# 32 whole expert tiles and eight split tiles in place of 47 whole tiles in a routed two-layer block

### Which function is being tuned?

```python
x = layernorm(x + attention(x))                      # 8 x 256 tokens of 128 features
logits = x @ Wr + br                                 # 16 experts
topv, topi = top_k(softmax(logits), 2)
h = relu(einsum('bsd,edh->bseh', x, W1) + b1)        # 128 -> 512, per expert
y = einsum('bseh,ehm->bsem', h, W2) + b2             # 512 -> 128, per expert
x = layernorm(x + sum over the two experts of topv * y)
```

### What does the change do?

The loop is built for 32 whole tiles and eight steps of two half tiles. A half tile has 64 rows; the two halves of a step belong to different experts. An expert's last remainder of up to 64 rows becomes a half tile. In a split step the W1 product is done per half, with 64 columns moving, and the W2 product per half into the lower or the upper 64 partitions, the two alternating. The weights of the halves are copied by DMA from HBM into buffers that the attention part has left free, three loads of 256 KB for each split step, issued during steps 8 to 31. ScalarE no longer copies W1 for these steps. The second tables get more columns and more VectorE operations ahead of them; of the unused matmuls six stand ahead of the second tables and four behind. The diagonal gate matrices are built in steps 8 to 39, before in steps 12 to 43.

```diff
-Q = (TOK * K2 + E * (P - 1)) // P
+S = P // 2
+FULL = TOK * K2 // P
+Q = FULL + E // 2
+QC = FULL + E
...
-DIAG_FROM = 12
-IDLE = 9
+IDLE = (6, 4)
...
+        homes = [t[:, F * m:F * (m + 1)] for t in
+                 (z_sb[:, :, :].rearrange("p t d -> p (t d)"), v_sb[:, :, :].rearrange("p t d -> p (t d)"),
+                  neg_l[:, :, :].rearrange("p s w -> p (s w)"), h_sb[:, :, :].rearrange("p t d -> p (t d)"),
+                  ht_sb[:, :], h_beta[:, :, :].rearrange("p t d -> p (t d)")) for m in range(NT * D // F)]
+        w1_pair, w2_pair = (homes[0::3], homes[1::3]), homes[2::3]
...
-        def loop(engine, step, cuts=()):
-
-            full = Q // DEPTH
-            for q in range(QE):
-                step(q, q % DEPTH, q // DEPTH, 0)
-            bounds = (QE // DEPTH,) + tuple(cuts) + (full,)
-            for n, (lo, hi) in enumerate(zip(bounds, bounds[1:])):
-                if lo < hi:
-                    with engine.Fori(lo, hi) as i:
-                        for k in range(DEPTH):
-                            step(DEPTH * i + k, k, i, n)
-            for q in range(DEPTH * full, Q):
-                step(q, q % DEPTH, full, len(bounds) - 1)
-
         def known(q):
             return isinstance(q, int)
+
+        def pair(q):
+
+            return known(q) and q >= FULL
+
+        def column(q, u):
+
+            return FULL + 2 * (q - FULL) + u
+
+        def halves(u):
+            return slice(S * u, S * (u + 1))
+
+        def loop(engine, step):
+
+            for q in range(QE):
+                step(q, q % DEPTH, q // DEPTH)
+            with engine.Fori(QE // DEPTH, FULL // DEPTH - 1) as i:
+                for k in range(DEPTH):
+                    step(DEPTH * i + k, k, i)
+            for q in range(FULL - DEPTH, Q):
+                step(q, q % DEPTH, q // DEPTH)
...
+            def expert(q, u):
+                return sp.value_load(bank[0:1, column(q, u):column(q, u) + 1], min_val=0, max_val=E - 1)
+
+            def load_pair(m):
+
+                j, n = m // 3, m % 3
+                e = expert(FULL + j, min(n, 1))
+                if n < 2:
+                    sp.dma_start(w1_pair[n][j], w1[:, bass.ds(e * F, F)]).then_inc(pair_in[j], 16)
+                else:
+                    sp.dma_start(w2_pair[j], w2[:, bass.ds(e * F, F)]).then_inc(pair_in[j], 16)
...
+            for q in range(QE, FULL):
                 fetch(q, q % DEPTH)
+                load_pair(q - QE)
+            for q in range(FULL, Q):
+                at = [address(column(q, u)) for u in range(2)]
+                sp.wait_ge(xt_done, q - DEPTH + 1)
+                sp.wait_ge(dst_ready, q - DEPTH + 1)
+                for u in range(2):
+                    sp.dma_start(xg[halves(u), q % DEPTH, :],
+                                 x_rows[bass.ds(at[u], S), :]).then_inc(x_in[q % DEPTH], 16)
...
+                    if pair(q):
+                        for u in range(2):
+                            lo = (c % 2) * P + S * u
+                            ins = nc.scalar.activation(hid[:, k % 2, c, halves(u)], ps_h[1][:, lo:lo + S], ACT.Relu,
+                                                       bias=by_q[:, c, column(q, u):column(q, u) + 1])
+                    else:
+                        ins = nc.scalar.activation(hid[:, k % 2, c, :], ps_h[1][:, (c % 2) * P:(c % 2 + 1) * P],
+                                                   ACT.Relu, bias=by_q[:, c, bass.ds(q, 1)])
...
+                    nc.vector.scalar_tensor_tensor(junk_e[:, 1, :], views["half_floor"][0:E, :], cnt[:, 1:2],
+                                                   ones[0:E, 0:E], ALU.is_lt, ALU.mult, accum_out=ntl[:, 1:2])
+                    link(nc.vector.scalar_tensor_tensor(junk_e[:, 2, :], views["tile_floor"][0:E, :], cnt[:, 1:2],
+                                                        ones[0:E, 0:E], ALU.is_lt, ALU.mult, accum_out=ntl[:, 2:3]))
+                    nc.vector.tensor_tensor(rest[:, 1:2], ntl[:, 1:2], done[:, :], ALU.subtract)
+                    nc.vector.tensor_tensor(rest[:, 2:3], ntl[:, 2:3], ntl[:, 1:2], ALU.subtract).then_inc(ntl_ready, 1)
...
+                    nc.vector.tensor_scalar(half_at[:, 0:1], ntl[:, 1:2], float(P), None, ALU.mult)
+                    link(nc.vector.tensor_copy(offs[:, r, :], ps_table[r][0:E, 0:4]))
+                    nc.vector.tensor_scalar(twice[:, :], offs[:, r, 3:4], 2.0, -float(FULL - QE), ALU.mult, ALU.add)
+                    nc.vector.tensor_scalar(from_q[:, lo:hi], iota, offs[:, r, 0:1], None, ALU.is_ge)
+                    nc.vector.tensor_tensor(lead[:, r:r + 1], offs[:, r, 0:1], done[:, :], ALU.subtract)
+                    link(nc.vector.scalar_tensor_tensor(half_at[:, 1:2], half_at[:, 0:1], views["first_row"][0:E, :],
+                                                        rest[:, 2:3], ALU.add, ALU.mult))
+                    nc.vector.scalar_tensor_tensor(place[:, :], twice[:, :], offs[:, r, 3:4], offs[:, r, 2:3], ALU.max,
+                                                   ALU.add)
+                    nc.vector.scalar_tensor_tensor(full_hot[:, lo:hi], iota, offs[:, r, 1:2], from_q[:, lo:hi],
+                                                   ALU.is_lt, ALU.mult)
                     link(nc.vector.scalar_tensor_tensor(base_row[:, r:r + 1], lead[:, r:r + 1], -float(P),
                                                         views["first_row"][0:E, :], ALU.mult, ALU.add))
+                    at = views["place"][0:E, lo:hi]
+                    nc.vector.tensor_scalar(half_hot[:, 0, lo:hi], at, place[:, :], rest[:, 2:3], ALU.is_equal, ALU.mult)
+                    nc.vector.tensor_scalar(half_hot[:, 1, lo:hi], at, place[:, :], half_at[:, 1:2], ALU.is_equal,
+                                            ALU.mult)
+                    link(nc.vector.scalar_tensor_tensor(want[:, 0, lo:hi], views["tile_rows"][0:E, lo:hi],
+                                                        base_row[:, r:r + 1], full_hot[:, lo:hi], ALU.add, ALU.mult))
+                    nc.vector.tensor_tensor(hot[:, lo:hi], full_hot[:, lo:hi], half_hot[:, 0, lo:hi],
+                                            ALU.add).then_inc(hot_ready, 1)
...
+                if pair(q):
+                    for u in range(2):
+                        lo = c * P + S * u
+                        ins = nc.vector.tensor_scalar(hid[:, k % 2, c, halves(u)], ps_h[0][:, lo:lo + S],
+                                                      by_q[:, c, column(q, u):column(q, u) + 1], 0.0, ALU.add, ALU.max)
+                    ins.then_inc(relu_dve, 1)
...
+                    for u, e in enumerate(banks):
+                        ins = nc.vector.tensor_tensor(yo[halves(u), k, :], ps_y[k % 2][halves(u), 0:D],
+                                                      b2_sb[halves(u), bass.ds(e * D, D)], ALU.add)
+                    ins.then_inc(yo_ready, 1)
...
+                    nc.tensor.matmul(ps_table[r][0:E, 3:4], ones[0:E, 0:E], rest[:, 1:2], start=True, stop=True)
+                    nc.tensor.matmul(ps_table[r][0:E, 2:3], views["to_bank"][0:E, :], rest[:, 2:3], start=True, stop=True)
+                    nc.tensor.matmul(ps_table[r][0:E, 0:1], views["to_bank"][0:E, :], rest[:, 1:2], start=True, stop=True)
                 nc.tensor.matmul(ps_table[r][0:E, 1:2], views["upto_bank"][0:E, :], rest[:, r:r + 1], start=True,
...
+            def idle(n):
 
                 for _ in range(n):
-                    nc.tensor.matmul(bank[0:LANES, 0:LANES], ones_bf[:, 0:LANES], ones_bf[:, 0:LANES], start=True,
-                                     stop=True)
-
-            def lead_in(n):
-                pe.wait_ge(ones_ready, 1)
-                small(ps_sl, n)
+                    nc.tensor.matmul(ps_x[:, 0:P], ident, ident, start=True, stop=True)
...
-            rows(0); offsets(1); tables(1); rows(1)
+            rows(0); offsets(1); idle(IDLE[0]); tables(1); rows(1)
...
+                    pe.wait_ge(pair_in[q - FULL], 16 * 3)
...
+                        for u in range(2):
+                            lo = (c % 2) * P + S * u
+                            ins = nc.tensor.matmul(ps_h[half][:, lo:lo + S], w1_pair[u][q - FULL][:, c * P:(c + 1) * P],
+                                                   xt[:, k % 2, halves(u)], start=True, stop=True)
...
+                rows = halves(0) if pair(q) else slice(0, P)
                 for c in range(FC):
                     if c == FC // 2:
                         pe.wait_ge(relu_act, q + 1)
-                    ins = nc.tensor.matmul(ps_y[k % 2][:, 0:D], hid[:, k % 2, c, :],
+                    ins = nc.tensor.matmul(ps_y[k % 2][rows, 0:D], hid[:, k % 2, c, rows],
                                            w2_sb[:, bass.ds(e * F + c * P, P)], start=c == 0, stop=c == FC - 1)
+                    if pair(q):
+                        ins = nc.tensor.matmul(ps_y[k % 2][halves(1), 0:D], hid[:, k % 2, c, halves(1)],
```

(160 more changed lines are left out.)

22 lines of the change are left out of this document (10 added, 12 removed).

### What did one profiled run look like?

The page is one execution under the profiler, slowest core; times in us unless marked ns, Lnnn a source line. Parts: engine busy times, 40 slices in busy tenths (PEclk is TensorE's granted clock), DMA queues, the critical chain, the costliest instruction groups (busy, mean ns, idle before and its releaser), DMA issues.

```text
span 190.6 us, 4919 instructions
## 1 busy us (share of the span) xinstructions
PE 158.9 (83%) x1122; PEld 138.7 (73%) x1123; DVE 107.0 (56%) x548; ACT 103.0 (54%) x278; POOL 90.3 (47%) x100
## 2 busy tenths in 40 slices
PE   0988958997545669899999999999999999983950
PEld 0426438762435668899999999999999999943950
DVE  0233789767596551575656565756565656510482
ACT  2273486444622303446566878777878777520083
POOL 4059420762774766676464646454645454540000
PEclk9999995556655555999999999999999999999695
DMA  4699999992110113132222121222221221007614
GB/s 149 189 330 172 335 423 420 411 411 74 42 44 28 56 59 84 56 99 76 83 57 68 35 71 35 76 55 70 52 75 44 66 73 49 0 2 230 212 57 165
DMA packets 16301, 23.98 MB, mean 126 GB/s; under 512 B 2800, under 2 KB 11640, under 8 KB 15136
## 3 DMA queue, kind: packets, MB, share of 16 engines
q1 hardware_dynamic: 13472, 19.36, 32.3%
q0 software_dynamic: 2528, 4.24, 6.3%
q10 hardware_dynamic: 288, 0.23, 0.4%
HBM read 17.48 MB, written 7.32 MB: 130 GB/s over the span
## 4 chain that ended last, share of the span: by engine, by line
PE 69%; DVE 12%; issue 8%; ACT 3%; DMA 3%; POOL 3%; POOLq 0%; DVEq 0%; ACTq 0%; SPq 0%
PE bank L1118 22%; PE bank L1130 22%; PE bank L1021 3%; PE bank L1106 3%; PE bank L988 3%; PE bank L997 2%; PE bank L1137 2%; PE bank L1078 2%; PE bank L1163 2%; PE bank L1167 2%; DMA h_sb<-y_rows 2%; DVE bst L621 2%; DVE v_sb L649 2%; PE bank L1010 2%; DVE z_sb L646 1%
## 5 line engine op out<-in xcount | busy, mean ns | idle before, releaser
L548 POOL DMA_INDIRECT y_rows<-yo,dst x47 | 46.2, 982 | 40.3 <-DVE yo L814 38.8
L1118 PE MATMUL bank<-xt,w_now 128*128 128x128 f32 x376 | 50.5, 277 | 0.6 <-DVE xt L798 0.5
L1130 PE MATMUL bank<-w_sb,hid 128*128 x376 | 49.5, 275 | 0.0
L1118 PEld LDWEIGHTS bank<-xt,w_now 128*128 128x128 f32 x376 | 45.8, 192 | 1.5 <-DVE xt L798 0.9
L1130 PEld LDWEIGHTS bank<-w_sb,hid 128*128 128x128 f32 x376 | 45.7, 192 | 0.0
L448 ACT ACTIVATE hid<-bank,by_q 128x128 f32<-128x128 f32 x94 | 29.4, 363 | 27.4 <-PE bank L1118 27.3
L537 POOL DMA_INDIRECT x_rows<-x_rows,slot x32 | 31.6, 987 | 25.1 <-DVE slot L701 11.1
L814 DVE TENSOR_TENSOR yo<-bank,b_sb 128x128 f32<-128x128 f32 x47 | 13.7, 291 | 31.5 <-PE bank L1130 31.4
L804 DVE TENSOR_SCALAR hid<-bank,by_q 128x128 f32<-128x128 f32 x94 | 30.2, 345 | 2.1 <-PE bank L1118 1.1
L443 ACT ACTIVATE w_now<-w_sb 128x512 f32 x47 | 29.4, 627 | 1.9 <-issue 1.7
L798 DVE COPY xt<-bank 128x128 f32<-128x128 f32 x47 | 13.3, 283 | 5.1 <-PE bank L1106 4.2
(11 more groups left out here) (149 smaller groups left out, 213.4 us busy)
## 6 DMA issues: line engine op xcount, KB each, us to landing
w_sb<-w SPq DMA_DIRECT2D x8, 1024.0 KB, 15.1
xg<-x_rows SPq DMA_DIRECT2D x47, 65.0 KB, 1.8
x_rows<-pad_rows SPq DMA_DIRECT2D x1, 1040.0 KB, 9.6
ht_sb<-h_t SPq DMA_DIRECT2D x4, 256.0 KB, 4.0
h_sb<-h SPq DMA_DIRECT2D x4, 256.0 KB, 5.4
b_sb<-b SPq DMA_DIRECT2D x1, 1024.0 KB, 26.6
h_sb<-y_rows SPq DMA_DIRECT2D x4, 256.0 KB, 4.8
ht_sb<-y_rows SPq DMA_DIRECT2D x4, 256.0 KB, 5.4
```

The costliest lines, as they stand in the source:

```text
L548: nc.gpsimd.indirect_dma_start(y_rows[:, :], bass.IndirectOffsetOnAxis(ap=dst[:, q:q + 1], axis=0), yo[:, q % DEPTH, :], None, bounds_chec ...
L1118: ins = nc.tensor.matmul(ps_h[half][:, (c % 2) * P:(c % 2 + 1) * P], w1_now[:, k % 2, c * P:(c + 1) * P], xt[:, k % 2, :], start=True, sto ...
L1130: ins = nc.tensor.matmul(ps_y[k % 2][:, 0:D], hid[:, k % 2, c, :], w2_sb[:, bass.ds(e * F + c * P, P)], start=c == 0, stop=c == FC - 1)
```

### How long did it take before?

| | |
|---|---|
| time of the profiled execution, and its span | 192.43 us, 190.6 us |
| TensorE busy | 158.9 us, 83% of the span |
| VectorE, ScalarE, GpSimd busy | 107.0, 103.0, 90.3 us |
| the chain that ended last, TensorE's share | 69%; the two matmul lines of the loop (L1118, L1130) 22% each |
| granted TensorE clock, share of full speed | 0.50 from 55 to 76 us, 0.90 from 76 to 80, 1.00 from 80 to 172 |
| TensorE busy from 90 to 160 us (inside the loop) | 70.00 us of 70.00 |
| share of time the DMA engines were busy, 110 to 160 us | 0.22 (61 GB/s) |
| fetch of a tile, 65 KB, issue to landing | 1.8 us (median of 47) |
| load of four experts' W1 or W2, 1 MB, issue to landing, several under way at once | 15.1 us (median of 8) |

### What did the forecast say?

TensorE was taken to bound the loop at 1.90 us a whole step. The sum 194.8 - 28.5 + 23.2 - 0.5 + 0.4 gave about 189.4, plus a microsecond for waits 190.4 us, range 188.2 to 195.0 us.

### Did it help?

The kernel now needs 3.1% more time.

The kernel with 32 whole and eight split steps took 200.41 us (median of 10 runs) against 194.21 us for the kernel before (10 runs): 1.031 times the time, 95% interval 1.026 to 1.036. Medians here are of all executions, ratios and intervals of the fast ones alone, so a ratio isn't exactly that of two medians. The profiled execution spans 198.8 us, 8.2 us more than before; the medians lie only 6.2 us apart, as the profiled execution before was 1.8 us shorter than its median. The share of TensorE in the chain that ended last fell from 69% to 37%, and SyncE's issuing sequencer, with 0% before, holds 25%.

A forecast was written before the change was run, and what follows sets the result against it.

The forecast's parts named there:

- The 6.3 MB of weights: Weight loads during the loop: with DMA engines 0.22 busy, a tile's fetch behind one load should still land in time.
- The sum of the loop: TensorE's loop: 15 whole steps fewer save 28.5 us, eight split steps cost 23.2 us, about 5.3 us gained.
- the microsecond that the forecast had added: Loop, at the change between whole and split steps: a microsecond added for waits, raising 189.4 to 190.4 us.
- The strongest way to a slower end: Split steps: W2 halves don't overlap, 16 records take 1.78 us, eight 3.65 us steps cost 29.2 us; ends at 196.4 us.
- The start: Ahead of the loop: fewer idle records against about 1.7 us more VectorE operations delaying the second tables; 0.5 us gained.
- The end: Last step of the loop: its split additions make it end some 0.4 us later.

### Why was the prediction wrong?

The measured time was 200.41 us, 6.2 us slower than before, where 190.4 us was forecast, and outside the range of 188.2 to 195.0 us. The main cause is SyncE, the engine whose queue issues the transfers. Between the fetches of the tiles it now also reads an expert number and issues a weight load, 24 times, and a fetch with a load takes 2.22 us of its serial time, more than the 1.90 us of a TensorE step. The 31 steps from tile 2 to tile 33 took 69.54 us in place of 59.47, and this loss of 10.1 us outweighed the 4.3 us that the split steps gained. With a fixed expert in each load, so that the read went and all bytes stayed, a fetch and a load took 1.63 us, the same 31 steps 60.53 us, and the kernel 189.34 us. With the instructions kept and each load cut from 256 KB to 2 KB, the 31 steps took 73.15 us and the kernel 201.0 to 204.4 us.

Point by point:

- *"The 6.3 MB of weights come while the DMA engines are 0.22 busy, and a tile's fetch behind one load should still land in time."* This is the step that failed. It weighed the bytes, which was right as far as it went: in the kernel with fixed experts TensorE didn't wait from 110 to 140 us, at 175 GB/s and a DMA share of 0.61. It left out the engine that issues them. Nothing in the sum stood for SyncE's time, though every load adds a read, register arithmetic and an issue of about 1.1 us in all to a queue that the next tile's fetch stands behind.
- *The sum of the loop, 5.3 us gained by eight split steps in place of 15 whole ones.* It came near. A split step took 3.01 us where 2.85 to 2.95 were computed: its W1 product, which halving the moving columns was not to make cheaper, 1.83 us for 1.75, its W2 product 1.02 for 1.0. The stretch with the split steps gained 4.27 us, and 4.80 us with the weight loads left out, so that SyncE had nothing to add. That kernel took 189.07 us, 1.3 us under the forecast; no wait of TensorE for a fetch shows in its loop, so the microsecond that the forecast had added for waits between the kinds of step wasn't needed there.
- *The strongest way to a slower end: the two halves of W2 don't overlap, and it ends at 196.4 us.* They overlap: 16 records in 1.02 us. The time did end on the slower side, by a way that the forecast had not named.
- *The start, 0.5 us gained: fewer unused matmuls against longer second tables.* It came out either way, by the execution. From the second tables' first matmul to the transpose of tile 2 the kernel before took 12.02 us and the change 13.43; its four variants, whose code there is the same on TensorE and VectorE, took 11.53 (fixed experts), 11.59 (numbers read ahead of the loop), 12.82 (loads of 2 KB) and 13.42 (no loads). So it lay between 0.5 us gained, as forecast, and 1.4 us lost. The granted clock goes with the difference: from 72 to 80 us it was, in the order of these variants, 0.79, 0.79, 0.67 and 0.54, and 0.50 in the change. With fixed experts the tables' matmuls took 1.35 us in place of the change's 1.93, the first W1 group 1.83 us in place of 2.07. What decides when the clock rises was not tried. The unused matmuls ahead of the tables did more than fill a wait, as they were meant to: in the change, at a clock of 0.50, they ran 2.93 us to 70.3 us, where VectorE had the tables' input ready at 69.65.
- *The end, 0.4 us later.* It was 0.19 us in the profiled execution of the change, and 0.9 to 1.2 us in those of its four variants, whose code there is the same.

The Trainium skill, "DMA: Bandwidth & Descriptors", section "Issuing engines are not separate DMA queues", says that issuing from several engines saves only the sequencer's time, which is usually small beside the DMA itself. Here a load landed 2.7 us after its issue and took 1.1 us of SyncE with its read, so it wasn't small, and being serial it, not the landing, set the pace. The Trainium skill, "Perfetto Trace Analysis", section "What "DMA-bound" means", names the issuing sequencer as a way of being DMA-bound apart from the DMA engines. The traces agree, with SyncE paced at 2.22 us a step while the DMA engines were 0.59 busy, though the two issues themselves are only 0.67 us of it, and the two reads with their arithmetic 0.84.

### What carries over to other kernels?

Before transfers are added to a queue, add up the issuing engine's serial time for one step, reads of addresses and register arithmetic included, and compare it with the step: a queue that holds a loop's own fetches has only the difference to spare, however idle the DMA engines are. Bytes and instructions are told apart by two runs, one that keeps the bytes and drops an instruction, one that keeps the instructions and drops the bytes. Reads moved out of the loop cost the same where they go, so they have to go where nothing waits for that engine: read ahead of the loop, 16 such numbers held up a fetch, TensorE stood for 3.93 us, and the kernel took 192.28 us in place of the 189.34 with fixed numbers. Whether the loads would have been free in another engine's queue was not tried.

### What was not expected of the hardware?

- A number read from SBUF into a register of SyncE took 0.27 us, with the register arithmetic behind it 0.15 us more; with the other instructions between, 16 such reads in a row took 0.55 us each. Reading and issuing came to 1.1 us for each transfer, against 0.33 us for the issue alone.
- A load of 2 KB in one partition was no cheaper to issue in its place than one of 256 KB in 128: the issue took 0.28 us against 0.33, and the register read behind it 0.48 us against 0.27, so the pair of fetch and load took 2.38 us against 2.22.
- Traffic of 175 GB/s in place of 68 (from 110 to 140 us, with the weight loads at fixed experts and without them) hardly slowed the loop, which keeps four tiles' buffers: 58.55 us against 57.66 for 30 whole steps, the first left aside because its clock differed.
